# Attention in two chunks: early fills for the second chunk, the output bias inside the projection, and single transfers of the softmax sums

**Profile.** The page is one execution under the profiler, slowest core; times in us unless marked ns, Lnnn a source line. Parts: engine busy times, 40 slices in busy tenths (PEclk is TensorE's granted clock), DMA queues, the critical chain, the costliest instruction groups (busy, mean ns, idle before and its releaser), DMA issues. The chain is left out here.

```text
span 2539.4 us, 49909 instructions
## 1 busy us (share of the span) xinstructions
PE 2145.0 (84%) x18104; PEld 1841.0 (72%) x18105; DVE 1063.3 (42%) x2476; ACT 826.4 (33%) x1472; POOL 740.5 (29%) x1011
## 2 busy tenths in 40 slices
PE   3999997897495997999996899990998997799992
PEld 2776866897374996776865899990676876699992
DVE  3552555221553344563556322224463555522222
ACT  0242241453210442242241254443143152133334
POOL 3253131343000002153141344331344142234441
PEclk9987996899795898998996699995898997599996
DMA  3322126111102200232126211112221224211114
GB/s 105 53 43 43 26 40 201 31 38 31 51 0 68 76 17 2 40 53 45 24 43 201 79 40 39 39 36 81 39 51 20 46 47 124 90 38 40 38 39 124
DMA packets 66438, 142.17 MB, mean 56 GB/s; under 512 B 23299, under 2 KB 49597, under 8 KB 65016
## 3 DMA queue, kind: packets, MB, share of 16 engines
q0 software_dynamic: 36448, 74.79, 13.7%
q1 hardware_dynamic: 29848, 65.40, 8.6%
HBM read 83.73 MB, written 25.07 MB: 43 GB/s over the span
## 5 line engine op out<-in xcount | busy, mean ns | idle before, releaser
L1239 PE MATMUL pH_f<-xT_f,own_f 96*128 96x128 f32 (+3 forms) x4224 | 512.5, 278 | 2.0 <-DVE xT_f L1308 2.0
L1239 PEld LDWEIGHTS pH_f<-xT_f,own_f 96*128 96x128 f32 (+1 forms) x4224 | 497.2, 194 | 3.6 <-DVE xT_f L1308 3.6
L1248 PE MATMUL pY_f<-w,hT_f 128*128 (+1 forms) x2112 | 374.7, 327 | 3.0 <-DVE y_f L1319 3.0
L525 DVE TENSOR_REDUCE nm_a<-banks_a 98x2 f32<-98x392 f32 x576 | 298.9, 561 | 165.8 <-PE banks_a L657 165.4
L1248 PEld LDWEIGHTS pY_f<-w,hT_f 128*128 128x128 f32 (+1 forms) x2112 | 339.1, 186 | 4.5 <-issue 4.2
L473 ACT ACTIVATE pr_a<-banks_a 98x784 f32<-98x784 f32 x288 | 235.3, 819 | 281.8 <-PE banks_a L697 171.4
L1286 ACT ACTIVATE hT_f<-pH_f 128x384 f32<-128x384 f32 (+1 forms) x352 | 168.1, 477 | 472.3 <-PE pH_f L1239 472.3
L657 PE MATMUL banks_a<-ka_a,qa_a 48*98 48x196 f32 x2304 | 255.4, 340 | 16.3 <-DVE nm_a L525 15.9
L1214 POOL DMA_INDIRECT expert_rows_out<-y_f,dst x144 | 142.5, 990 | 430.7 <-DVE y_f L1319 421.2
L681 PE MATMUL banks_a<-qa_a,ka_a 49*98 49x196 f32 x2304 | 236.5, 343 | 6.7 <-issue 3.4
L657 PEld LDWEIGHTS banks_a<-ka_a,qa_a 48*98 48x98 f32 x2304 | 179.0, 162 | 70.9 <-DVE nm_a L525 55.8
(11 more groups left out here) (201 smaller groups left out, 2640.4 us busy)
## 6 DMA issues: line engine op xcount, KB each, us to landing
w<-in_L_w_dram SPq DMA_DIRECT2D x6, 4608.0 KB
qa_a<-bias_a POOLq DMA_DIRECT2D x144, 98.0 KB, 4.2
rows_c<-expert_rows_out SPq DMA_DIRECT2D x40, 294.0 KB
qa_a<-qk_a POOLq DMA_DIRECT2D x72, 98.0 KB, 3.8
ka_a<-qk_a POOLq DMA_DIRECT2D x72, 98.0 KB, 4.5
expert_rows_in<-xn POOLq DMA_DIRECT2D x12, 588.0 KB, 29.7
inv_a<-inverses POOLq DMA_DIRECT2D x132, 49.0 KB, 2.2
rel<-in_L_rel_dram SPq DMA_DIRECT2D x3, 1792.0 KB
```

Of the source, the lines that this page charges most:

```text
L525: dve.tensor_reduce(nm[:, g % 2, hh, j], banks[0:T, score_bank(u, hh), 0:DUO].rearrange("p (t k) -> p t k", t=2), AX.X, ALU.max, negate=Tr ...
L1239: ins = pe.matmul(pH[:, k % 2, g, j * rows:(j + 1) * rows], own[0:kk, k % 2, kt, f:f + P], xT[0:kk, k % 2, kt], start=kt == 0, stop=kt == 1)
L1248: ins = pe.matmul(pY[:, 0:C], hT[:, k % 2, j], w2[:, bass.ds(e * (KF * C) + j * C, C)], start=j == 0, stop=j == KF - 1)
```

**Timings so far.**

- time, median of 3 runs: 2522.42 us (2518.32 to 2524.55)
- profiled execution, its own time: 2541.47 us
- its span in the trace: 2539.4 us
- mean granted TensorE clock, share of full speed: 0.888
- busy: TensorE (PE) / weight loads (PEld): 2145.0 us (84%) / 1841.0 us (72%)
- busy: VectorE (DVE) / ScalarE (ACT) / GpSimd (POOL): 1063.3 us (42%) / 826.4 us (33%) / 740.5 us (29%)

**Reference program.**

```python
x = x + conv(_ln_c(x), ...)           # layer norm over channels, then:
qkv = x @ qkv_w + qkv_b
attn = einsum('bqd,bkd->bqk', q * scale, k)
attn = attn + rel_h[:, :, :, :, None] + rel_w[:, :, :, None, :]   # from q and relative positions
attn = softmax(attn, axis=-1)
out = einsum('bqk,bkd->bqd', attn, v)
return out @ proj_w + proj_b
```

**Change tried.** The first twelve of the second chunk's 32 fills (8 transposes and 4 query products) move into the first chunk's last six double steps. They use the three score banks there, and VectorE empties all of them. The output bias becomes a row of the projection's weights, at the partition that holds a sum multiplied by its own inverse, so GpSimd's two additions and the clearing of `inv` go. The four stores of a pair's sums become one store, and the four broadcasts of the inverses one broadcast to 128 partitions. On VectorE, inverting and scaling come one step later, and the scaling of the last two pairs of heads moves between the second chunk's fills. One wait ahead of the second chunk's first keyed scores is split over two steps.

```diff
@@ -292,15 +291,20 @@
...
-    by = ["dve" if n % 2 else "act" for n in range(NF)]
-    emptied_total = {e: by.count(e) for e in ("act", "dve")}
-    emptied_count = {e: [by[:n + 1].count(e) for n in range(NF)] for e in ("act", "dve")}
+    EARLY = 3 * DUOS
+    FROM = STEPS - EARLY + 2
+    by = [["dve" if n % 2 or c and n < EARLY else "act" for n in range(NF)] for c in range(NCH)]
+
+    def emptied_by(e, c, n):
+
+        return sum(b.count(e) for b in by[:c]) + by[c][:n + 1].count(e)
...
+        def fill_bank(c, n):
+
+            return BANK_S + n % S_BANKS if c and n < EARLY else n % 2
...
@@ -425,10 +433,8 @@
 
                 P_ = c * PAIRS + p
                 pool.wait_ge(s_o, DUOS * (P_ + 1))
-                for k in range(4):
-                    row = k * OUT_SLOT + HD
-                    pool.dma_start(chip.row_sums[P_, k:k + 1], oT[row:row + 1, p]).then_inc(s_sum_out, 16)
-                pool.wait_ge(s_sum_out, 64 * (P_ + 1))
+                pool.dma_start(chip.row_sums[P_], oT[HD:P:OUT_SLOT, p]).then_inc(s_sum_out, 16)
+                pool.wait_ge(s_sum_out, 16 * (P_ + 1))
                 if P_:
                     pool.wait_ge(s_inv_out, 16 * P_)
...
                 if P_:
                     pool.wait_ge(s_scaled_o, DUOS * P_)
-                for k in range(4):
-                    row = k * OUT_SLOT
-                    pool.dma_start(inv[row:row + HD], chip.inverses[P_, k:k + 1].broadcast_to([HD, CT // 2])).then_inc(s_wide, 16)
-
-            def out_bias(c):
-                pool.wait_ge(s_xn, DUOS * (c + 1))
-                at = chip.res[:, c * CTILES:(c + 1) * CTILES, :]
-                pool.tensor_tensor(at, at, chip.ob[:].unsqueeze(1).broadcast_to([T, CTILES, C]), ALU.add).then_inc(s_bias, 1)
+                pool.dma_start(inv[:], chip.inverses[P_].unsqueeze(1).broadcast_to([4, OUT_SLOT, CT // 2])).then_inc(s_wide, 16)
...
-            pool.memset(inv[:], 0.0).then_inc(s_zero, 1)
             pool.wait_ge(s_onehot, BUFS)
-            pool.wait_ge(s_zero, 1)
-            out_bias(0)
...
                         spread_sums(c, p - BUFS)
-                if c == 0:
-                    out_bias(1)
...
             for c in range(NCH):
-                for n in range(NF):
-                    if by[n] == "dve":
+                for n in range(EARLY if c else 0, NF):
+                    if by[c][n] == "dve":
                         empty(dve, "dve", c, n)
-                        if c and n == 11:
+                        if c and EARLY < n < EARLY + 2 * DUOS:
+                            scale(c - 1, PAIRS - 2, (n - EARLY) // 2)
+                        if c and n == EARLY + 2 * DUOS + 1:
                             invert(c - 1, PAIRS - 1)
                         if c and n >= slots_01 and (n - slots_01) // 2 < DUOS:
                             scale(c - 1, PAIRS - 1, (n - slots_01) // 2)
...
                 if c:
-                    dve.wait_ge(s_bias, c)
                     for jj in range(CHUNK):
...
-                    p, i = divmod(s - CHUNK - 5, CHUNK)
+                    p, i = divmod(s - CHUNK - 6, CHUNK)
                     if p >= 0 and i == 0:
                         invert(c, p)
-                    p, i = divmod(s - 2 * CHUNK - 2, CHUNK)
+                    p, i = divmod(s - 2 * CHUNK - 3, CHUNK)
                     if p >= 0 and i < DUOS:
                         scale(c, p, i)
+                    if c + 1 < NCH and s >= FROM:
+                        empty(dve, "dve", c + 1, s - FROM)
+                if c + 1 < NCH:
+                    for n in range(STEPS - FROM, EARLY):
+                        empty(dve, "dve", c + 1, n)
                 if c == NCH - 1:
                     invert_last(0)
                     invert_last(1)
-                for g in range(DUOS):
-                    scale(c, PAIRS - 2, g)
+                    for g in range(DUOS):
+                        scale(c, PAIRS - 2, g)
...
             def fill(c, n):
                 kind, a, b = fills[n]
+                if n in reads:
+                    for e in ("act", "dve"):
+                        pe.wait_ge(s_emptied[e], emptied_by(e, c, reads[n]))
+                if c and n == EARLY:
+
+                    for e in ("act", "dve"):
+                        pe.wait_ge(s_emptied[e], emptied_by(e, c, n - 1))
                 if n >= 2:
-                    pe.wait_ge(s_emptied[by[n - 2]], c * emptied_total[by[n - 2]] + emptied_count[by[n - 2]][n - 2])
-                dst = banks[:, n % 2]
+                    pe.wait_ge(s_emptied[by[c][n - 2]], emptied_by(by[c][n - 2], c, n - 2))
+                dst = banks[:, fill_bank(c, n)]
...
                 if s == 0:
+                    pe.wait_ge(s_neg, c * NG + 2)
+                    if c:
+                        pe.wait_ge(s_side_out, side(c, "o", CHUNK - 2))
+                if s == 1:
                     pe.wait_ge(s_side_out, side_count[0] if c == 0 else 3 * CHUNK)
-                    pe.wait_ge(s_neg, c * NG + 2)
...
-                for n in range(NF):
-                    if n in reads:
-                        for e in ("act", "dve"):
-                            pe.wait_ge(s_emptied[e], c * emptied_total[e] + emptied_count[e][reads[n]])
+                for n in range(EARLY if c else 0, NF):
                     fill(c, n)
...
                     if s + AHEAD < CHUNK:
                         values(c, s + AHEAD + 1)
+                    if c + 1 < NCH and s >= FROM:
+                        if s == FROM:
+                            pe.wait_ge(s_max, 2 * (c + 1) * STEPS)
+                        fill(c + 1, s - FROM)
+                        fill(c + 1, s - FROM + 1)
                     if s >= 2:
                         weigh(c, s - 2)
...
         wo = np.zeros((2, 2, OUT_SLOT, PAIRS, C), np.float32)
         wo[:, :, 0:HD] = o.reshape(PAIRS, 2, HD, C).transpose(1, 2, 0, 3)
+        wo[:, 0, HD, 0] = f(n + "proj_b")
...
```

More of the change, by code:

```diff
@@ L96, in __init__ @@
         self.vb = sb("vb", [T, C])
-        self.ob = sb("ob", [T, C])
         self.rel8 = sb("rel8", [P, 2, GRID, P])
@@ L134, in mixer_loads @@
     d = chip.d
-    held = {"wqk": chip.wqk, "wv": chip.wv, "wo": chip.wo, "qkb": chip.qkb, "vb": chip.vb, "ob": chip.ob,
+    held = {"wqk": chip.wqk, "wv": chip.wv, "wo": chip.wo, "qkb": chip.qkb, "vb": chip.vb,
             "rel8": chip.rel8, "rel4": chip.rel4}
@@ L301, in side @@
         return c * CHUNK + jj if kind == "v" else 2 * CHUNK + jj
-    s_xn, s_bias, s_fill, s_emptied = sem("normed"), sem("out_bias"), sem("bank_filled"), {e: sem(f"emptied_by_{e}") for e in ("act", "dve")}
+    s_xn, s_fill, s_emptied = sem("normed"), sem("bank_filled"), {e: sem(f"emptied_by_{e}") for e in ("act", "dve")}
     s_side, s_side_out = sem("side_filled"), sem("side_emptied")
@@ L310, in attention @@
         "sums_stored", "sums_in", "sums_inverted", "inverses_stored", "inverses_in", "heads_scaled"))
-    s_onehot, s_ones, s_zero, s_weights = sem("onehots_set"), sem("ones_set"), sem("inverses_zeroed"), sem("keys_scaled")
+    s_onehot, s_ones, s_weights = sem("onehots_set"), sem("ones_set"), sem("keys_scaled")
     s_last, s_tail, s_stats = sem("projected"), sem("residual_added"), sem("stats_taken")
@@ L360, in empty @@
             kind, a, b = fills[n]
-            src = banks[:, n % 2]
+            src = banks[:, fill_bank(c, n)]
             done = s_emptied[name]
@@ L411, in scatter @@
                 for e in ("act", "dve"):
-                    pool.wait_ge(s_emptied[e], c * emptied_total[e] + emptied_count[e][last])
+                    pool.wait_ge(s_emptied[e], emptied_by(e, c, last))
                 for hh in range(2):
@@ L488, in _ @@
                 for n in range(NF):
-                    if by[n] == "act":
+                    if by[c][n] == "act":
                         empty(act, "act", c, n)
@@ L551, in scale @@
             def scale(c, p, g):
-                dve.wait_ge(s_wide, 64 * (c * PAIRS + p + 1))
+                dve.wait_ge(s_wide, 16 * (c * PAIRS + p + 1))
                 at = slice(g * HW, (g + 1) * HW)
@@ L607, in _ @@
                 scale_last(g)
-            dve.wait_ge(s_bias, NCH)
             for jj in range(CHUNK):
@@ L757, in _ @@
                     if s == -AHEAD:
-                        pe.wait_ge(s_emptied["act"], (c + 1) * emptied_total["act"])
-                        pe.wait_ge(s_emptied["dve"], (c + 1) * emptied_total["dve"])
+                        for e in ("act", "dve"):
+                            pe.wait_ge(s_emptied[e], emptied_by(e, c, NF - 1))
                     if s % GROUP == 2 and 0 <= (s + 6) // GROUP < NG:
@@ L1606, in layout @@
         wo[:, :, 0:HD] = o.reshape(PAIRS, 2, HD, C).transpose(1, 2, 0, 3)
+        wo[:, 0, HD, 0] = f(n + "proj_b")
         a[k + "wo"] = wo.reshape(P, PAIRS, C)
         a[k + "qkb"] = np.ascontiguousarray(b[0:2 * C].reshape(QKT, P).T)
-        a[k + "vb"], a[k + "ob"] = rows(b[2 * C:], T), rows(f(n + "proj_b"), T)
```

(1 more changed line is left out.)

**Forecast.** TensorE was taken to set the time at the boundary between an attention layer's two chunks. Gains of 30 (fills) + 5 (bias waits) + 5 (clock) + 3 (store and broadcast) = 43 us gave 2479 us, between 2460 and 2502; faster 0.92.

**After the run.** The kernel now needs 3.6% more time.

| | before | after |
|---|---|---|
| time, median of the timed runs | 2523.49 us | 2645.68 us |
| ratio after / before, 95% interval | | 1.0364 [1.0290, 1.0438] |
| span of the profiled execution | 2539.4 us | 2610.8 us |
| mean granted TensorE clock | 0.888 | 0.871 |
| busy TensorE (PE), 18104 matmul records in both | 2145.0 us | 2179.7 us |

The medians are over all four runs of each kernel; two of the four after (2661.04 and 2673.20 us) were slow ones, and the ratio is taken from fast runs alone.

The account below looks back on a forecast made before the run.

Parts of the forecast that it names:

- one store of the sums and one broadcast: Attention layers: one of each instead of four shortens the wait for the last sums, 3 us in all.
- the POOL chain ahead of the scatter: GpSimd's queue before the scatter: should hardly change, as should the first chunk's opening and the steady steps; no gain counted.
- The early fills: Chunk boundary: about 15 us of fills move into the first chunk's last steps; 10 us net per layer, 30 for three.
- the room in those steps: First chunk's last six double steps: TensorE's slack swallows more than half of the moved fills; some 5 us come back.
- The bias on GpSimd: Removing the addition ends VectorE's slowed scaling and TensorE's wait for row maxima: about 5 us in three layers.
- 5 us of clock: Layer 0, first chunk's end: without the stall the clock may stay up; could be worth 10 us, counted as 5.
- The rival that was named: Last steps: low clock leaves no room, VectorE held by sums' transfers stalls TensorE; about 2532 us, no separate chance given.

**Why the prediction was wrong.**

The forecast was 2479 us, faster; it came to 2645.68 us, ratio 1.0364 [1.0290, 1.0438].

**Main cause: the single broadcast of the inverses.** The prediction counted one store of the sums and one broadcast, instead of four each, as a gain of 3 us, a shorter wait for the last sums. It did not price how long one transfer of that shape takes to land. One transfer of 392 KB whose source begins with a dimension of 4 landed in 7.9 us (median), with four of its packets under way at a time and about a quarter of the DMA engines' time in use; the four of before landed in 2.2 us each. In VectorE's program the scaling stands ahead of row maxima and evictions; while it waited for the inverses (up to 11 us), it held them. TensorE then waited 2.9 us between steps in layer 0, and 8.5 to 8.8 us at each chunk boundary. Behind the wait between steps the granted clock was 0.58 from 140 to 160 us, where it had been 1.00. In the kernel before, this one edit alone gave 2628.11 us, ratio 1.0384 [1.0303, 1.0465]. Taken out of the changed kernel, with the same bytes in four transfers, it gave 2536.57 us, ratio 0.9991 [0.9950, 1.0032]. Both ways round it is the whole loss. Between the two profiled executions, 71.4 us apart in span, TensorE was busy 34.7 us longer with the same 18104 matmul records, at a mean granted clock of 0.871 instead of 0.888, and idle 36.7 us longer, so roughly half of the loss is lower clock and half is waiting. What the single store of the sums costs or gains was not run alone.

**Second step that failed: that the POOL chain ahead of the scatter would hardly change.** VectorE's inverting had moved one step later. GpSimd waits for it in order, with the next scatter behind it. With the broadcast back in four transfers, TensorE waited 1.6 to 2.7 us in each layer's second chunk for the fifth pair's slots, and fell to half clock behind that. Inverting and scaling one step earlier again took the kernel from ratio 0.9991 to 0.9873 [0.9828, 0.9917], 2511.61 us, and these waits were gone. From the load of the sums to the scatter's first issue GpSimd's queue took 7.1 us in the kernel before (layer 2, second chunk), 11.9 us with the late inverting and 9.4 us with the early one. So 2.5 of the 4.8 us more came from the later inverting; the rest is about a gap of 2.3 us between two issues, which stayed. With 4.8 us more and a wait of 2.7 us, the slack was about 2 us (an estimate), and no row of the prediction measured it.

**The early fills: mechanism right, size too large.** The forecast was 15 us out of each boundary, 5 us back in the last steps, 10 us net. With the four transfers and the earlier inverting, layer 2's boundary takes 27.7 us (1143.29 to 1170.95) instead of 41.7, 14.0 us less. But the last steps grew by 7.5 us in layer 2 (in the changed kernel 23.5 us from the last turning of maxima to the boundary, instead of 16.0), so the net is about 6.5 us per layer. The term that was mis-sized is the room in those steps, which was to swallow more than half of the moved fills: they took 9.3 us there (four groups of transposes at 0.88 us, two of query products at 2.90), and 7.5 of them came back. A double step with transposes took 3.51 us (from the weighing at 1169.83 to the next at 1173.34) where it had taken 2.70, so 0.8 of 0.88 us went onto TensorE. Leaving the early fills out, with four transfers, cost about 9 us (ratio 1.0027 [0.9989, 1.0064] against 0.9991 [0.9950, 1.0032], so the size is not settled), where 30 us were forecast.

**The bias on GpSimd: right in kind.** Taking the addition off GpSimd was to bring 5 us of waits and 5 us of clock. The scaling that took 3.37 us beside the addition takes 0.36 us. In layer 0 the clock between 190 and 200 us is 1.00 instead of 0.50, which agrees with a half clock that followed the addition's stall. The early fills are not needed for it: with four transfers and without early fills, but with the addition gone, layer 0's last steps ran at 1.00 too (160 to 190 us). The bias was not run alone; its 5 + 5 us are not settled by themselves.

**The rival that was named** (half clock in the last steps, VectorE held by the sums' transfers, 2532 us) had VectorE held by the transfers right. But the last steps ran at full clock, and the loss was 3.6% where the rival had 0.4%.

In sum: with four transfers and the earlier inverting, what is left of the change (early fills, bias in the projection, one store of sums) is worth 1.3%, about 32 us (21 to 43 by the interval), where the forecast had 43.

**What to carry to other kernels.**

Merging transfers can make them slower, as here: look at the first dimension of both sides, and at the DMA share while the transfer is alone, before counting issues saved. A transfer that an in-order engine waits for is priced by what stands behind the wait in that engine's program, here the row maxima and evictions that TensorE lives on. Moving a small operation by one step needs the slack of everything that waits for it in another queue; it is read from the time between the last landing and the first use.

**What the runs showed of the hardware.**

A short wait can cost TensorE more than its length. After the wait of 2.67 us for the scatter, with four transfers alone, a group that took 0.86 us took 1.51 us. The 10 us from 1274 ran at clock 0.50 with TensorE busy all the time (DMA share and GB/s last):

```profile
1264.00:1274.00 10.00, 7.33 (x92) 5.59 (x88) 4.27 (x10) 3.87 (x7) 5.51 (x11) 0.90 0.51 95
1274.00:1284.00 10.00, 10.00 (x67) 7.42 (x67) 3.59 (x8) 2.82 (x5) 6.42 (x13) 0.50 0.45 89
1284.00:1294.00 10.00, 10.00 (x125) 7.26 (x121) 5.37 (x12) 3.87 (x7) 1.17 (x2) 0.92 0.21 41
```

It did 67 records there and 125 in the 10 us behind it. Not every such wait does this: in the kernel before, a wait of 1.67 us for the row maxima at 1136.82 left the clock at 1.00 from 1130 to 1150.

GpSimd's queue shows one long gap between two issues in each attention layer's second chunk, for which the trace has no releaser. In the kernel before it is 2.3 us, between two issues of the scatter (layer 2: 1204.58). In all four kernels with four transfers to 32 or 16 partitions and the single store it is 2.3 us, at the first spreading of the inverses. In the changed kernel it is 6.4 to 8.6 us, ahead of a store of sums. Its cause stays open.
